# Fills, masks and adds in fewer or larger pieces, and another order at the end of pass 3, in a graph network of four passes

**Profile.** One profiled execution on the slowest core, in us unless ns is written; L12 is line 12 of the kernel. 1 busy time (PEld: TensorE's weight loads), 2 busy tenths in 40 slices (PEclk: granted clock), 3 DMA queues, 4 the chain that ended last, 5 costly groups with the idle time before them and its releaser, 6 DMA issues. The chain is left out here.

```text
span 1852.5 us, 30895 instructions
## 1 busy us (share of the span) xinstructions
PE 1433.5 (77%) x8976; PEld 1159.1 (63%) x8976; DVE 1160.9 (63%) x5423; ACT 1003.8 (54%) x2550; POOL 1296.5 (70%) x1240
## 2 busy tenths in 40 slices
PE   3676888876748888777777479988988886788885
PEld 1555777765626766665665257777776775677774
DVE  3555777755514333233323189999998895499998
ACT  1555777754502222222222068878887773377776
POOL 5776777777777777777777777777777773344443
PEclk8777988886879889888888699999999997799998
DMA  8999999953349999986675257887887851489996
GB/s 238 245 262 271 289 250 254 256 152 106 94 144 294 315 298 314 306 245 212 202 218 153 62 168 255 276 273 256 263 270 254 256 171 61 182 321 369 371 367 233
DMA packets 377535, 441.09 MB, mean 238 GB/s; under 512 B 258876, under 2 KB 284732, under 8 KB 377304
## 3 DMA queue, kind: packets, MB, share of 16 engines
q1 hardware_dynamic: 332276, 358.42, 63.0%
q0 software_dynamic: 43936, 77.19, 14.2%
q10 hardware_dynamic: 1156, 3.50, 0.6%
HBM read 248.87 MB, written 193.42 MB: 239 GB/s over the span
## 5 line engine op out<-in xcount | busy, mean ns | idle before, releaser
L487 POOL DMA_INDIRECT third<-work,row_i x196 | 196.6, 1003 | 91.0 <-issue 57.9
L487 POOL DMA_INDIRECT first<-work,half_i x196 | 196.8, 1004 | 64.2 <-issue 58.2
L487 POOL DMA_INDIRECT second<-work,half_i x196 | 199.1, 1016 | 59.7 <-issue 58.5
L482 POOL DMA_INDIRECT work<-first,src_i x196 | 196.5, 1003 | 62.5 <-issue 58.5
L482 POOL DMA_INDIRECT work<-second,src_i x196 | 192.2, 981 | 62.3 <-issue 58.5
L456 PE MATMUL psum<-ones,ident 128*128 128x512 f32 x350 | 173.2, 643 | 57.5 <-DVE work L1217 26.0
L774 ACT ACTIVATE work<-work,shift,rstd 128x96 f32<-128x96 f32 (+1 forms) x392 | 150.2, 456 | 117.6 <-DVE shift L743 117.5
L1660 POOL TENSOR_TENSOR rstd<-var_eps,minus_half 128x8 f32<-128x8 f32 x49 | 112.0, 2286 | 134.8 <-DVE var_eps L1704 130.0
L475 DVE SCALAR_TENSOR_TENSOR aggs<-follows,aggs,psum 97x128 f32<-97x128 uint8 x585 | 197.3, 337 | 1.7 <-PE psum L845 0.9
L967 DVE TENSOR_TENSOR work<-work 128x192 f32<-128x192 f32 x98 | 30.9, 356 | 221.9 <-DMA work<-first,src_i 221.9
L482 POOL DMA_INDIRECT same<-in_x,src_i x128 | 128.7, 1006 | 47.1 <-issue 38.4
(11 more groups left out here) (146 smaller groups left out, 3843.1 us busy)
## 6 DMA issues: line engine op xcount, KB each, us to landing
work<-in_x SPq DMA_DIRECT2D x96, 384.0 KB
work<-first SPq DMA_DIRECT2D x48, 768.0 KB
work<-second SPq DMA_DIRECT2D x39, 768.0 KB
first<-fill SPq DMA_DIRECT2D x25, 750.0 KB
second<-fill SPq DMA_DIRECT2D x25, 750.0 KB
third<-zeros SPq DMA_DIRECT2D x25, 750.0 KB
first<-work SPq DMA_DIRECT2D x48, 384.0 KB
second<-work SPq DMA_DIRECT2D x48, 384.0 KB
```

The source lines that it names most:

```text
L482: pool.indirect_dma_start(to[:, k, :], None, table, at).then_inc(done, 16)
L487: pool.indirect_dma_start(table, at, of[:, k, :], None).then_inc(done, 16)
```

**Old kernel.**

| | value |
|---|---|
| time, median of 3 (lowest to highest) | 1855.68 us (1854.18 to 1861.93) |
| profiled execution: its time, its span | 1854.2 us, 1852.5 us |
| passes 1 / 2 / 3 / 4, about, in the span | 0-520 / 520-1020 / 1040-1597 / 1599-1852 us |
| GpSimd busy, 300 to 400 us (pass 1) | 77.03 us, 76 indirect DMAs |
| DMA share and rate, 100 to 200 us (pass 1) | 1.01, 270 GB/s |
| VectorE busy, 1480 to 1530 us (pass 3) | 47.31 of 50 us |
| VectorE busy, 1530 to 1580 us (end of pass 3) | 28.39 of 50 us, TensorE clock 0.76 |
| VectorE busy, 1620 to 1853 us (pass 4) | 220.11 of 233 us |
| a fill of `first` or `second` | 750 KB, 25 of each |

**Reference program.**

```python
h = relu(layernorm(x))                                   # pass 1
h = relu(mean_aggr(h, src, dst) @ Wl1.T + bl1 + h @ Wr1.T)
x = x + mean_aggr(h, src, dst) @ Wl2.T + bl2 + h @ Wr2.T # pass 2
h = relu(layernorm(x))                                   # pass 3
e = concat([h[src], edge_attr])
m = (gelu(e @ mW1 + mb1) @ mW2 + mb2) * sigmoid(gelu(e @ gW1 + gb1) @ gW2)
a = segment_sum(m, dst, 50000)
u = gelu(concat([h, a]) @ uW1 + ub1) @ uW2 + ub2         # pass 4 from gelu on
out = x + layernorm(h + u) * ln_g + ln_b
```

**Patch.** In pass 1 three fills of `first` are issued per tick, not two (those of `second` still begin at tick 13), and the mask of a unit's followers is one operation, not four. In pass 2 the adds of two tiles become adds of four. In pass 3 the add of lnb to a kept step comes a tick later, and TensorE's last six ticks have the order of the others. In pass 4 two kept steps come first and the other eight are spread over the rest.

```diff
@@ -601,7 +601,7 @@
 
                         if n == 0:
                             sp.wait_ge(s_fill_rows, 32)
-                        for c in range(2 * n, min(2 * n + 2, FILLS)):
+                        for c in range(3 * n, min(3 * n + 3, FILLS)):
                             fill_half(sp, c, first, fill1, s_filled1)
                         if 0 <= n - 13 < FILLS:
                             fill_half(sp, n - 13, second, fill2, s_filled2)
@@ -699,12 +699,10 @@
                         return last
 
                     def mask_follows(u):
-                        for k in range(Q):
-                            here = line[:, u % 3, 1 + k * P:1 + (k + 1) * P]
-                            before = line[:, u % 3, k * P:k * P + 1]
-                            last = nc.vector.tensor_tensor(follows[:, u * Q + k, :], here,
-                                                           before.broadcast_to([P, P]), ALU.is_equal)
-                        last.then_inc(masked, 1)
+                        here = by_tile(line[:, u % 3, 1:1 + Q * P])
+                        before = by_tile(line[:, u % 3, 0:Q * P])[:, :, 0:1]
+                        nc.vector.tensor_tensor(follows[:, u * Q:(u + 1) * Q, :], here,
+                                                before.broadcast_to([P, Q, P]), ALU.is_equal).then_inc(masked, 1)
 
                     def step(new, old, summing, finished):
                         t = T + Q
@@ -955,17 +953,15 @@
                     def add(n, h):
                         p, s = lines(n), n % 3
                         dve.wait_ge(loaded[s], arrivals(n, 3))
-                        for t in range(h * H, (h + 1) * H, 2):
-                            v = in_rows[0:p, s, :].rearrange("p (t d) -> p t d", t=T)[:, t:t + 2, :]
-                            last = nc.vector.tensor_tensor(v[:, :, 0:D], v[:, :, 0:D], v[:, :, D:2 * D], ALU.add)
-                        last.then_inc(added, 1)
+                        v = in_rows[0:p, s, :].rearrange("p (t d) -> p t d", t=T)[:, h * H:(h + 1) * H, :]
+                        nc.vector.tensor_tensor(v[:, :, 0:D], v[:, :, 0:D], v[:, :, D:2 * D],
+                                                ALU.add).then_inc(added, 1)
 
                     def add_edges(u):
                         dve.wait_ge(gathered[u % 4], 16 * Q * use(u, 4))
-                        for q in range(0, Q, 2):
-                            v = by_tile(edge_rows[:, u % 4, :])[:, q:q + 2, :]
-                            last = nc.vector.tensor_tensor(v[:, :, 0:D], v[:, :, 0:D], v[:, :, D:2 * D], ALU.add)
-                        last.then_inc(edge_added, 1)
+                        v = by_tile(edge_rows[:, u % 4, :])
+                        nc.vector.tensor_tensor(v[:, :, 0:D], v[:, :, 0:D], v[:, :, D:2 * D],
+                                                ALU.add).then_inc(edge_added, 1)
 
                     def finish(u):
                         s = u % 4
@@ -1362,8 +1358,15 @@
                     def number(t, lag):
                         return t - lag if 0 <= t - lag < UNITS else None
 
+                    def biased_at(t):
+
+                        soon, late = number(t, ROWS_BEHIND + 1), number(t, ROWS_BEHIND + 2)
+                        if soon is not None and soon < FIRST_KEPT:
+                            return soon
+                        return late if late is not None and late >= FIRST_KEPT else None
+
                     for t in range(UNITS + 6):
-                        step(t, number(t, 0), number(t, ROWS_BEHIND), number(t, ROWS_BEHIND + 1), number(t, 4), number(t, 5),
+                        step(t, number(t, 0), number(t, ROWS_BEHIND), biased_at(t), number(t, 4), number(t, 5),
                              number(t, 6))
 
                 @block.scalar
@@ -1491,9 +1494,8 @@
                         pe.wait_ge(carried, Q * (u + 1))
                         if u >= 1:
                             pe.wait_ge(result, u)
-                        ahead = u + 6 >= UNITS
                         if u + 4 >= ROWS_BEHIND:
-                            pe.wait_ge(rows_copied, min(2 * (u + 4 - ROWS_BEHIND) + (0 if ahead else 1), 2 * STEPS))
+                            pe.wait_ge(rows_copied, min(2 * (u + 4 - ROWS_BEHIND) + 1, 2 * STEPS))
                         for k in range(Q):
                             last = nc.tensor.matmul(bank(OUT, 512)[:, k * D:(k + 1) * D],
                                                     aggs[0:D, s, k * P:(k + 1) * P], uw1e[:, :], start=True, stop=True)
@@ -1518,8 +1520,7 @@
                         pe.wait_ge(rows_cols, 2 * n + h + 1)
                         if n >= 1 and h == 0:
                             pe.wait_ge(rows_copied, 2 * n)
-                        ahead = n + 2 + ROWS_BEHIND >= UNITS
-                        weighed = min(n + ROWS_BEHIND - 4 + (1 if ahead else h), UNITS)
+                        weighed = min(n + ROWS_BEHIND - 4 + h, UNITS)
                         if weighed > 0:
                             pe.wait_ge(result, weighed)
                         if h == 1:
@@ -1533,10 +1534,9 @@
                     pe.wait_ge(ones_set, 3)
                     warm(9)
                     behind = ROWS_BEHIND
-                    ticks(UNITS, (6, lambda u: weigh(u) if u + 6 >= UNITS else None),
-                          (2 + behind, lambda n: multiply_rows(n, 0)), (2, hide), (3, message), (1, turn),
-                          (6, lambda u: weigh(u) if u + 6 < UNITS else None), (4, aggregate),
-                          (2 + behind, lambda n: multiply_rows(n, 1)), (1 + behind, turn_rows))
+                    ticks(UNITS, (2 + behind, lambda n: multiply_rows(n, 0)), (2, hide), (3, message), (1, turn),
+                          (6, weigh), (4, aggregate), (2 + behind, lambda n: multiply_rows(n, 1)),
+                          (1 + behind, turn_rows))
 
 
         def fourth_pass():
@@ -1555,7 +1555,7 @@
 
             order, stay, load_next = [], FIRST_KEPT, 0
             for j in range(STEPS):
-                if j * KEPT % STEPS < KEPT:
+                if j < 2 or (j + 1) * (KEPT - 2) % (STEPS - 2) < KEPT - 2:
                     order.append(stay)
                     stay += 1
                 else:
```

**Predicted.** It took GpSimd to bound passes 1 and 2, a loop through three engines the end of pass 3, and VectorE pass 4. Its sum was 1855.7 + 8 - 17 - 1 = 1845.7 us, range 1834 to 1856.

**Effect.** New time over old: 1.0057, so slower.

The changed kernel took 1867.01 us (median of 4 runs, 1865.91 to 1869.46) beside 1854.93 us before: the ratio is 1.0057, 95% interval 1.0031 to 1.0083. It is slower, by 12 us, where 1845.7 us was forecast and 1834 to 1856 us given as the range.

The account below looks back on a forecast made before the run.

Parts of the forecast that it names:

- Pass 4, "minus 1 us": Pass 4, bound by VectorE: its second add waited 2.5 us for loads, a kept step needs fewer; minus 1 us.
- Pass 1, +8 us: Pass 1: step 10's load queues behind 25 fills, not 20, about 14 us; the pass ends about 8 us later.
- The mask of a unit as one operation, and pass 2's adds of four tiles, 0 us: Passes 1 and 2: both shorten VectorE's work, but GpSimd binds both passes; 0 us.
- End of pass 3, minus 17 us: Last ticks of pass 3: nearly all 24.9 us of a three-engine loop's waits go, less losses in some ticks; minus 17 us.
- 7.5 us at a time: End of pass 3: the wait of VectorE's add of lnb for ScalarE's normalising, 24.9 us in all.
- The other side: Passes 1 and 3: fills delay early steps 22 us or more, pass 1 loses 17, pass 3 gains only 14; 1858 us.

**Why the prediction was wrong.**

The main cause of the 12 us that the kernel lost is the new order of pass 4's steps. Pass 4 grew from 253.2 to 275.7 us. With the old order of steps put back alone, the kernel took 1847.7 us and pass 4 256.2 us. The mechanism is a buffer count: in each of six runs of five loaded steps, the load of x1 waits for a result one step later than it did, SyncE's in-order queue stands for that time with stores and loads behind it, and VectorE, the bound of the pass, stalls for 3 to 6 us, at five of the six behind a store that lands late. With a fifth buffer for x1, and the same order and bytes, pass 4 took 253.9 us and the kernel 1844.1 us. Against the kernel before on the same chip, the rest of the change plus that buffer is a ratio of 0.9921 (0.9891 to 0.995).

- **Pass 4, "minus 1 us": the step that failed.** The prediction looked only at the start of the pass, where a kept step needs fewer loads. That was right and under-sized: the start gave 3.7 us, and a stall of 1.2 us went. It did not ask what taking two kept steps from the rest does to the others' spacing, five before and six after, nor what four buffers allow. The measured sum was +22.5 us.
- **Pass 1, +8 us: right in mechanism, too small.** More fills ahead of the early loads delay the messages that the last gathers wait for, and that costs more than the earlier fills give. SyncE issued the load of step 10 at 144.69 us, not at 126.14, and the messages of unit 10 came 18.5 us later, where 14 us was reckoned from 3.75 MB at 270 GB/s. The first put came 14.3 us later and pass 1 took 11.0 us longer; why the stretch behind the first put became 3.3 us shorter was not separated. With two fills a tick put back alone, pass 1 took 534.6 us beside 547.5 to 549.4 us for the three-fill kernels of the same chip, and the kernel 1852.8 us. Two terms were off. The five fills are 3.84 MB (750 KB of 1,024 bytes each), and 3.84 MB in 18.6 us is 207 GB/s: 270 GB/s was the rate of all transfers together, and the fills have only a part of it. And the forecast's own figures, 14 us of delay less the 4.5 us of waiting for the fills that it replaces, give 9 to 10 us, not 8. The Trainium skill, page "DMA: Bandwidth & Descriptors", section "Queues, rings and completion order", says that each DMA engine takes the descriptors of a ring in ring order; the trace shows the delay one step earlier, in the order in which SyncE issues.
- **The mask of a unit as one operation, and pass 2's adds of four tiles, 0 us: borne out in pass 2, open in pass 1.** GpSimd bound both passes from the first put on. Pass 2 changed by 2.1 us, less than the 5.4 us by which it differed between traces of the same code, although VectorE's 196 masks and 294 adds became 49 and 147. In pass 1 the kernel with two fills and the whole mask took 534.6 us and the kernel before 539.7 us in a trace taken at another time, and neither part was run alone; so some us of gain by the mask are neither shown nor excluded.
- **End of pass 3, minus 17 us: right in size (minus 18.6), half wrong in reason.** The prediction gave both parts a share: the old order of TensorE, which takes a product out from behind a copy, and the later add of lnb. TensorE's order did it all: with it alone pass 3 took 526.3 us, beside 523.2 to 526.3 us with both, and the add of lnb in its old tick waited 0.8 us in all. The later add alone took 541.6 us, nothing gained: VectorE's next instruction, the gate, waited for ScalarE instead, 5.97 and 6.41 us where the add had waited 7.5. What closed the loop was a product that waited for the copy of the same tick's sums. That the size came out all the same is in part luck: it was taken from the wait of the add, and that wait goes with TensorE's order alone. "7.5 us at a time" was the longest of five waits that took 5.0 us on average.
- **The other side.** The prediction's strongest way to a slower kernel reached 1858 us by a larger loss in pass 1 and a smaller gain in pass 3, and had no loss in pass 4. The measured 1867 us lay 11 us above the range's end for that reason, in an outcome (slower by over 0.5%) that had a chance of 0.05.

What stays open: with the store issued ahead of the load of x1, and nothing else changed, pass 4 took 270.9 us, 3 to 9 us less than the kernels with the old order of the two. The trace names the next store, held up behind the same load, as what the engines then wait for; no run changed that one alone. Nor was the new order of steps run without the rest of the change, and two fills a tick together with the old order of steps was not run either.

**What to carry to other kernels.**

When steps of two kinds share a ring of buffers, the longest run of one kind sets how far back each wait reaches: count, for the longest run, which step each buffer is waited from, before spacing them anew. A wait in an in-order DMA queue holds all that stands behind it, so one late buffer can stall engines that never use it; a spare buffer there was worth 20 to 22 us of a pass of 275 us, exchanging two entries of the queue 3 to 9 us. And taking away the wait that a profile shows gains nothing if another operand of the same late producer is needed next: here moving the waiting add left 541.6 us of 542.0.

**What the runs showed of the hardware.**

While the fills ran in the changed kernel (14 to 145 us) the DMA engines' share was 0.99 and all transfers together moved 255 GB/s. Five more fills of 750 KB ahead of a load cost it 18.6 us, which is 207 GB/s (3.84 MB by 18.6 us). Most of that time SyncE itself stood in the issue of the fills, 8.3 to 8.9 us for three of them, so that a load behind them was not even issued. The fills write pieces of 384 bytes; the Trainium skill, "DMA: Bandwidth & Descriptors", section "Specifications", gives 512 bytes as the smallest transfer for line rate. No run here changed the size of the pieces.
